# Product keys: the next pair's queries and score parts made inside this pair's attention

## The chip, the cores and the metric

The kernel runs on all 8 cores of one Trainium2 chip as one program; each core computes its own part of the output from the full input, and no core waits for another. The time is the device time of the slowest core in microseconds (us). Engines are named as in the profile: PE (TensorE matmul), PEld (its weight load), DVE (VectorE), ACT (ScalarE), POOL (GpSimd), SP (SyncE, which only issues DMAs here). PSUM has 8 banks of 512 float32 columns.

## The reference, cut to what matters

The program is a four-layer audio tower. The change touches one stage of the third layer, an attention whose keys and values come from a product-key memory, with 8 heads.

```python
def _pk(x, Wq_pk, pk_keys):
    q = (x @ Wq_pk).reshape(b, n, 2, 8, 32).transpose(2, 0, 1, 3, 4)
    sim = einsum('pbnhd,pkhd->pbnhk', q, pk_keys)      # 64 scores on each of two sides
    scores, idx = top_k(sim, 16)                       # best 16 of each side
    score = all 16 x 16 sums of the two sides
    final_scores, pk_idx = top_k(score, 16)            # best 16 of the sums
    return softmax(final_scores), indices
q = (x @ Wq).reshape(b, n, 8, 64) * 64 ** -0.5
kv_scores, indices = _pk(x, Wq_pk, pk_keys)
k = einsum('bnhk,bnhkd->bnhd', kv_scores, keys_table[indices])
v = einsum('bnhk,bnhkd->bnhd', kv_scores, values_table[indices])
out = causal softmax attention of q, k, v in each head, then @ Wo
```

The kernel gathers nothing. For each token it ranks the two sides, takes the middle between the 16th and the 17th best sum as a cut, and then goes through all 64 x 64 key sums on PE: what lies above the cut gets its exponential, everything else 0, and the product with the table is a matmul.

## The kernel before, in words

A core works on one sequence of 744 tokens (6 tiles of 124). `product_keys` (L2387) handles the 8 heads as 4 pairs, one call of `key_pair(g)` (L2275) for each. A pair is written out by hand in three stages; nothing is planned automatically, each engine runs its instructions in the order of the program and waits on semaphores, and each `block()` ends with all engines meeting.

**Prologue** (`key_scores`, L2200). PE makes the queries of both heads (four matmuls of 372 columns, L2212), turns the cuts (six transposes, L2215), makes the side queries of the next pair (two matmuls, L2218), and multiplies the queries with the side keys (eight matmuls, L2227). A float32 matmul shows as two records. ACT and DVE copy each result out of PSUM; each score part is written by ACT and corrected by DVE (`SPLIT`, L2245 and L2261). SP copies the parts between partitions, four DMAs for each of the four units (L2270, L2272). PE waits for the last correction before the loop begins.

**Loop** (`key_pair`, L2303 to L2385, the same block). 128 steps: PE spreads a pair of key scores (L2317), ACT takes exponentials (L2343), DVE keeps what is above the cut (L2373), PE multiplies with the table three steps later (two records, L2333). A unit has 32 steps and needs the copied parts from its step 16. Spread over the steps, DVE ranks the sides of the next pair (`rank_sides`, `rank_pairs`), POOL adds the candidates, PE and ACT make the side scores tile by tile (L2057, L2064). The last pair does this too, for nobody.

**Attention** (`softmax_attention`, L644). 12 tiles of queries in a software pipeline over `i` from 0 to 15: PE does `scores(i)` (L693, L697), `turn(i-2)` (L708), `weigh(i-3)` (L728) and `unturn(i-4)` (L737); DVE does the row maximum, `take(i-3)` (L777) and, at `i` = 10 and 16, `finish` (L784 to L791); ACT the exponentials (L838) and the copies of turned tiles (L830). Here too, at `i` = 5 and 8, DVE makes the cut and the totals for the next pair (`cut` L2123, `cut_totals` L2135), and SP loads the tables and weights of the next pair. `keep` (L411) issues idle matmuls on a tile of zeros; there is one of 5 matmuls at `i` = 1 and one of 11 at the end.

Ahead of the first pair run: a block that projects the side queries (`project`, L601), `first_cuts` (L2155), in which DVE ranks the sides of all six tiles while PE has little to do, and a block that fills constants (DVE L2407 to L2411, POOL L2400) beside 41 idle matmuls.

Of the kernel before, what the change touches and what calls it, by code (L numbers as in the profile page):

```python
# [45 lines left out]
L = P * NT  # L46
# [39 lines left out]
LOWEST = -3.0e38  # L86
PI_DOWN = 3.1415925
# [56 lines left out]
def layout(i):  # L144
# [120 lines left out]
    for l in range(DEPTH):  # L265
# [20 lines left out]
        "jobs_ready", "jobs_done", "maxima_placed", "rows_cleared_0", "rows_cleared_1"]  # L286
# [30 lines left out]

class Tower:

    def __init__(self, nc, ctx, where, dram):  # L320
# [10 lines left out]
        self.arrived = ctx.enter_context(nc.semaphore("weights_arrived"))  # L331
        self.PS = ctx.enter_context(nc.psum_tensor("psum", [128, 8 * 512], F32))
# [311 lines left out]
    def softmax_attention(self, units, scale, causal, loads=None, n_loads=0, own=False, values=(), cuts=False):  # L644
# [27 lines left out]
        sums = lambda u: self.RS[:, 8 * (u % 2):8 * (u % 2) + nt]  # L672
        with self.block() as block:
            if loads is not None:
                @block.sync
                def _(sp):
                    if values:
                        sp.wait_ge(s["values_ready"], 2)
                    loads(sp)
                    sp.wait_ge(s["loaded"], n_loads)  # L680

            @block.tensor
            def _(pe):
# [75 lines left out]
                self.keep(pe, 1.2, 0)  # L759

            @block.vector
            def _(dve):
# [30 lines left out]
                for i in range(N + 5):  # L793
# [5 lines left out]
                    if i == 5 and cuts:  # L799
                        self.cut(dve, link)  # L800
                    if i == 8 and cuts:
                        self.cut_totals(dve, link)
                    if 0 <= i - 3 < N:
                        take(i - 3)
                    if 0 <= i - 5 and (i - 5) % nt == nt - 1:
                        finish((i - 5) // nt)
                    if 0 <= i - 2 < N and late[i - 2]:
                        g = i - 2
                        dve.wait_ge(s["turned"], n_late(g + 1))
                        if g >= 3:  # L810
                            dve.wait_ge(s["pv_ready"], g - 2)
                        dve.tensor_copy(PT[g % 3][:, 4 * P:keys(g) * P], T(1)[0:P, 0:(keys(g) - 4) * P])\
                           .then_inc(s["turned_d"], 1)

            @block.scalar
            def _(act):
                self.tables(act, ACT.Exp)
                for i in range(N + 2):
# [3 lines left out]
                    if i == 7 and cuts:  # L822
                        self.cut_exponentials(act)
                    if i >= 2:
# [6 lines left out]
                    if i < N:  # L831
# [1303 lines left out]
    def cut_totals(self, dve, link):  # L2135
# [12 lines left out]
        link(dve.tensor_copy(total, high))  # L2148
# [6 lines left out]
    def first_cuts(self):  # L2155

        self.project([("c", self.CW8[0][:, 0:4 * PKD], self.XT[:, 0:L], self.QP, None)])
        with self.block() as block:
            @block.tensor
            def _(pe):  # L2160
                for t in range(NT):
                    self.side_scores(pe, t, self.CW8[0], self.bank(7))

            @block.scalar
            def _(act):
                self.tables(act, ACT.Exp)
                for t in range(NT):
                    self.copy_sides(act, t, self.bank(7))
                self.cut_exponentials(act)

            @block.vector
            def _(dve):
                steps = RankSteps(self.s["rank_steps"])
# [6 lines left out]
                dve.wait_ge(self.s["pairs_ranked"], NT)  # L2180
                link = self.chain(dve, self.s["step_dve"])
# [4 lines left out]
            def _(pool):  # L2186
                for t in range(NT):
                    self.candidates(pool, t)

    def load_cuts(self, sp, g, i, sem):  # L2190

        sp.dma_start(self.CW8[i], self.dram["cut_weights"][bass.ds(g, 1)].rearrange("o p c -> (o p) c")).then_inc(sem, 16)

    def load_heads(self, sp, g, sem):

        for j in range(2):
            sp.dma_start(self.TABLES[j], self.dram["tables"][bass.ds(2 * g + j, 1)].rearrange("o p c -> (o p) c")).then_inc(sem, 16)
            sp.dma_start(self.HWH[j], self.dram["head_weights"][bass.ds(2 * g + j, 1)].rearrange("o p c -> (o p) c")).then_inc(sem, 16)

    def key_scores(self, block):  # L2200

        s = self.s
        QM = [self.C1, self.C2]
        units = [(j, h) for j in range(2) for h in range(2)]
        cols = lambda h: slice(EVEN[h][0], EVEN[h][0] + EVEN[h][1])
        width = lambda h: EVEN[h][1]
        part = lambda u, x: self.SPLIT[:, u, x, 0:width(u % 2)]
        X = lambda u, x: self.bank(4 * x + u)[0:128, 0:width(u % 2)]
        @block.tensor
        def _(pe):  # L2210
            for u, (j, h) in enumerate(units):
                pe.matmul(self.bank(4 + u)[0:128, 0:width(h)], self.HWH[j][:, 0:2 * D], self.XT[:, cols(h)],  # L2212
                          start=True, stop=True).then_inc(s["prod_ready"], 1)
            for t in range(NT):
                last = pe.transpose(self.bank(t // 4)[0:6, P * (t % 4):P * (t % 4) + P], self.CUT[:, t, :], self.w("ident")[0:P, 0:P])  # L2215
            last.then_inc(s["turned"], 1)
            for h in range(2):
                pe.matmul(self.bank(2 + h)[:, 0:width(h)], self.CW8[1][:, 0:4 * PKD], self.XT[:, cols(h)],  # L2218
                          start=True, stop=True).then_inc(s["keys_turned"], 1)
            pe.wait_ge(s["turned_a"], 2)  # L2220
            pe.wait_ge(s["turned_d"], 2)
# [645 lines left out]
```

## Time and profile before

| what | value |
|---|---|
| median of 3 runs | 1814.9 us (1813.24 to 1816.94) |
| profiled execution, its own time | 1814.92 us |
| span of its slowest core (core 3) | 1813.4 us (all cores 1801.0 to 1813.4) |
| busy shares of the span | PE 87%, DVE 60%, ACT 42%, POOL 6% |
| mean granted TensorE clock | 0.943 on core 3, 0.946 on both dies |
| product-key stage on core 3 | 861.9 us to about 1539.3 us |

All times are microseconds on core 3 from the start of its span. The profiled execution is within 0.02 us of the median, so sums made on its spans can be put against the median directly; 1.5 us of its time lie outside the span. PEclk 1.00 is the upper level of the clock (2.4 GHz), 0.50 the lower (1.2 GHz).

### The profile page before, as it was taken

To read this page: it belongs to the slowest core of one execution; us is meant where nothing else is said; L and a number is where in the kernel's file an instruction comes from. 1 tells how busy PE (TensorE), PEld (TensorE's weight loads), DVE (VectorE), ACT (ScalarE), POOL (GpSimd) and SP (SyncE) were. 2 spreads that over 40 slices of the span, in tenths; PEclk is the share of its full clock that TensorE was granted. 3 is DMA by queue.
4 is the path that set the end of the run, shared out by engine and by line. 5 is a ranking of instruction groups with operands and counts; after the bars stand their busy time and mean duration, and the time that the engine had idled before them with its cause. 6 is when DMAs were issued, how large, how long until landed. Compare 5 with 4: busy or idle time off the path is not lost. (4 is left out here: it accounts for less than half of the span.)

```text
span 1813.4 us, 32392 instructions; the slowest of 8 cores (1801.0 to 1813.4 us)
## 1 busy us (share of the span) xinstructions
PE 1581.7 (87%) x8858; PEld 1123.4 (62%) x8858; DVE 1089.9 (60%) x3541; ACT 757.8 (42%) x1494; POOL 109.8 (6%) x352
## 2 busy tenths in 40 slices
PE   7889998899996899978299989989998998877888
PEld 4666775676676555576166656666665666656755
DVE  6656445645445654254778768857976885544544
ACT  3246513225521344513056546645654663333232
POOL 2100010200011000000201001100100110000200
PEclk9999989999988888889599999999999999999998
DMA  6300000000003100000010030021012003100000
GB/s 164 86 1 2 1 1 1 1 1 1 1 1 105 76 1 1 1 1 1 1 35 1 28 116 3 1 111 35 1 56 90 1 2 116 60 12 12 1 1 3
DMA packets 15445, 51.49 MB, mean 28 GB/s; under 512 B 2696, under 2 KB 7688, under 8 KB 13480
## 3 DMA queue, kind: packets, MB, share of 16 engines
q1 hardware_dynamic: 15272, 49.42, 8.7%
q8 instruction: 80, 1.31, 0.3%
q14 instruction: 93, 0.76, 0.1%
HBM read 43.12 MB, written 0.10 MB: 24 GB/s over the span
## 5 line engine op out<-in xcount | busy, mean ns | idle before, releaser
L2333 PE MATMUL psum<-hidden,tables 128*128 128x372 f32 x1024 | 403.9, 478 | 2.0 <-DVE hidden L2373 2.0
L414 PE MATMUL psum<-nothing_bf,ident_bf 124*124 124x248 bf16 x2455 | 312.4, 287 | 83.9 <-PEq L399 79.4
L414 PEld LDWEIGHTS psum<-nothing_bf,ident_bf 124*124 124x124 bf16 x2455 | 287.1, 146 | 102.9 <-issue 100.4
L2343 ACT ACTIVATE hidden<-psum 128x372 f32<-128x372 f32 x512 | 245.8, 482 | 169.7 <-PE psum L2317 154.1
L2317 PE MATMUL psum<-score_parts,pair_of_keys 128*128 128x372 f32 x512 | 308.7, 607 | 0.0
L2373 DVE SCALAR_TENSOR_TENSOR hidden<-psum,hidden 128x372 f32<-128x372 f32 x512 | 270.1, 539 | 60.5 <-ACT hidden L2343 56.5
L2333 PEld LDWEIGHTS psum<-hidden,tables 128*128 128x128 f32 x1024 | 183.4, 190 | 66.0 <-issue 6.8
L2317 PEld LDWEIGHTS psum<-score_parts,pair_of_keys 128*128 128x128 f32 x512 | 97.0, 190 | 59.8 <-issue 0.6
L408 ACT ACT_TABLE_LOAD x47 | 60.3, 1283 | 111.8 <-PEq L399 111.8
L1744 DVE TENSOR_TENSOR expert_hidden<-expert_hidden,psum 128x372 f32<-128x372 f32 x144 | 71.4, 542 | 50.5 <-ACT expert_hidden L1730 50.4
L1730 ACT ACTIVATE expert_hidden<-psum,weights_sequences 128x372 f32<-128x372 f32 x144 | 72.7, 571 | 44.6 <-PE psum L1674 44.5
L1274 DVE TENSOR_REDUCE block_maxima<-psum 124x4 f32<-124x496 f32 x96 | 53.7, 604 | 32.9 <-PE psum L1175 24.2
L769 DVE TENSOR_REDUCE neg_max_of_part<-psum 124x1 f32<-124x744 f32 (+4 forms) x66 | 42.9, 649 | 49.6 <-PE psum L697 43.6
L1674 PE MATMUL psum<-token_parts,mixture_weight_parts 128*128 128x372 f32 x288 | 70.1, 345 | 2.1 <-PEq L399 2.0
L2112 POOL TENSOR_TENSOR pair_candidates<-best_of_side 124x32 f32<-124x32 f32 (+4 forms) x150 | 27.3, 215 | 603.9 <-DVE best_of_side L2077 603.9
L838 ACT ACTIVATE probs<-psum,neg_max_of_part 124x744 f32<-124x744 f32 (+4 forms) x66 | 43.2, 655 | 47.6 <-DVE neg_max_of_part L770 41.1
L1674 PEld LDWEIGHTS psum<-token_parts,mixture_weight_parts 128*128 128x128 f32 x288 | 48.5, 188 | 21.6 <-issue 21.6
L830 ACT ACTIVATE probs_t_of_part<-psum 124x496 f32<-124x496 f32 (+1 forms) x66 | 32.7, 495 | 62.7 <-PE psum L708 62.0
L1692 PE MATMUL psum<-expert_hidden,weights_sequences 128*64 128x372 f32 x288 | 53.8, 490 | 0.5 <-DVE expert_hidden L1744 0.5
L1172 PE MATMUL psum<-head_keys,head_queries 128*124 128x496 f32 (+3 forms) x128 | 45.2, 409 | 6.7 <-DMA head_queries<-zero_rows 4.5
L693 PE MATMUL psum<-picked_kv,attention_queries 128*124 128x512 f32 (+6 forms) x128 | 46.3, 465 | 4.2 <-PEq L399 4.2
L2083 DVE MATCH_REPLACE8 side_scores<-best_of_side,side_scores 124x64 f32<-124x64 f32 x240 | 47.5, 208 | 0.0
(515 smaller groups left out, 2455.1 us busy)
## 6 DMA issues: line engine op xcount, KB each, us to landing
tables<-in_tables SPq DMA_DIRECT2D x10, 2048.0 KB, 13.5
windows<-in_x SPq DMA_DIRECT2D x12, 504.0 KB
score_parts<-score_parts SPq DMA_DIRECT2D x64, 93.0 KB, 2.2
key_head_weights<-in_head_weights SPq DMA_DIRECT2D x10, 288.0 KB, 13.6
layer_weights<-in_layers SPq DMA_DIRECT2D x5, 480.0 KB, 4.4
tables<-in_pack_late SPq DMA_DIRECT2D x1, 1872.0 KB, 7.1
weights_own<-in_pack_own SPq DMA_DIRECT2D x1, 1692.0 KB, 10.8
expert_hidden<-in_mixture SPq DMA_DIRECT2D x1, 1152.0 KB, 15.5
```

The costliest lines, as they stand in the source:

```text
L408: act.preload_act_table(func)
L414: pe.matmul(self.bank(bank)[0:P, 0:2 * P], self.identb[:, :], self.still[:, :], start=True, stop=True)
L1274: dve.tensor_reduce(BM(n)[:, a, 4 * h:4 * h + size[h]], B[0:P, 0:size[h] * P].rearrange("p (b c) -> p b c", c=P), AX.X, ALU.max).then_inc( ...
L1674: last = pe.matmul(U(n), wt, src[:, cols(h)], start=(k == 0), stop=(k == 1))
L1692: pe.matmul(O(h)[D * c:D * c + D], out_w(e, c), G(n), start=(e == 0 and c == 1), stop=(e == experts - 1), skip_group_check=True).then_inc( ...
L1730: act.activation(G(n), U(n), ACT.Gelu, bias=hidden_bias(e, c)).then_inc(s["hidden_act"], 1)
L1744: dve.tensor_tensor(G(n), G(n), B(n // 2), ALU.mult).then_inc(s["hidden_used"], 1)
L2083: last = dve.match_replace(out=sides[:, g], in_to_replace=v16[:, g, 8 * r:8 * r + 8], in_values=sides[:, g], imm_value=LOWEST)
L2317: pe.matmul(Z(n), self.PICK[:, 128 * (c % 8):128 * (c % 8) + 128], self.SPLIT[:, u, c // 8, 0:width(u)], start=True, stop=True).then_inc(s ...
L2333: pe.matmul(KV(u), self.TABLES[u // 2][:, 128 * c:128 * c + 128], PK(m), start=(c == 0), stop=(c == NC - 1)).then_inc(s["pv_ready"], 1)
L2343: act.activation(E(n), Z(n), ACT.Exp).then_inc(s["exp_ready"], 1)
L2373: dve.scalar_tensor_tensor(PK(n), Z(n), 0.0, E(n), ALU.is_gt, ALU.mult).then_inc(s["picked"], 1)
```

## The change

- The prologue becomes 16 numbered jobs (`PairJobs`, `pair_job`, `pair_job_act`, `pair_job_dve`): 0 to 3 queries, 4 and 5 side queries, 6 and 7 turned cuts, 8 to 15 score parts. In the attention of pair g, PE issues the jobs of pair g+1 at the end of pipeline steps 1 to 14 (`NEXT_STEPS`), in one PSUM bank (bank 3, later also 0 and 1: `NEXT_BANKS`); a job waits until ACT and DVE have emptied the bank of the job before it.
- `cut` and `cut_totals` move from steps 5 and 8 to steps 2 and 5.
- Both `keep` calls of the attention go where a pair follows.
- The queries and head weights get a second buffer (in `PT` and `KT`). Head weights, cut weights and the first table of the next pair are loaded in the loop, the second table in the attention; the waits are on semaphores that are never cleared.
- The copies between partitions are issued at the start of the loop's stretch (units 1 to 3; for the first pair all four), unit 0 in the attention.
- For the first pair, the projection, the queries, the constants (ACT instead of DVE) and six memsets on POOL (before: two, and two on DVE) go into `first_cuts`, followed by a `keep` of 46 matmuls on PE that starts when the ranking is done. A block `first_scores` does jobs 6 to 15, with a `keep` of 14 matmuls. The block of constants goes.
- The last pair makes no side scores, rankings, cuts or loads; the last but one makes no side queries.

```diff
+NEXT_STEPS = {1: [0], 2: [1], 3: [2], 4: [3], 5: [4], 6: [5], 7: [6], 8: [7], 9: [8], 10: [9], 11: [10], 12: [11, 12], 13: [13, 14], 14: [15]}
+NEXT_BANKS = [3] * 11 + [0, 1, 3, 0, 1]
@@ softmax_attention, PE
                     if i == 1:
-                        self.keep(pe, 0.6, 5)
+                        if following is None:
+                            self.keep(pe, 0.6, 5)
                         make_values()
...
                         unturn(i - 4)
-                self.keep(pe, 1.2, 0)
+                    for k in NEXT_AT.get(i, ()) if following is not None else ():
+                        self.pair_job(pe, following, jobs, k)
+                if following is None:
+                    self.keep(pe, 1.2, 0)
@@ softmax_attention, DVE
-                    if i == 5 and cuts:
+                    if i == 2 and following is not None:
                         self.cut(dve, link)
-                    if i == 8 and cuts:
+                    if i == 5 and following is not None:
                         self.cut_totals(dve, link)
+                    for k in NEXT_AT.get(i - 1, ()) if following is not None else ():
+                        if k >= 8:
+                            self.pair_job_dve(dve, jobs, k)
                     if 0 <= i - 3 < N:
                         take(i - 3)
...
+                    for k in NEXT_AT.get(i, ()) if following is not None else ():
+                        if k < 8:
+                            self.pair_job_dve(dve, jobs, k)
@@ softmax_attention, ACT, at the end of each step
+                    for k in NEXT_AT.get(i, ()) if following is not None else ():
+                        self.pair_job_act(act, following, jobs, k)
@@ pair_job (PE)
+        before = jobs.earlier(k)
+        if before is not None:
+            if jobs.act(before):
+                pe.wait_ge(s["jobs_done_a"], jobs.act(before))
+            if jobs.dve(before):
+                pe.wait_ge(s["jobs_done_d"], jobs.dve(before))
@@ first_cuts, PE
+                pe.wait_ge(s["pairs_ranked"], NT)
+                self.keep(pe, 5.0, 6)
@@ key_pair, loop
-            self.key_scores(block)
+            @block.sync
+            def _(sp):
+                self.copy_parts(sp, range(4) if g == 0 else range(1, 4))
+                if more:
+                    self.load_head_weights(sp, g + 1, self.heads_here)
+                    self.load_cuts(sp, (g + 2) % (PKH // 2), self.cuts_here)
+                    sp.wait_ge(s["pv_ready"], 2 * NC)
+                    self.load_table(sp, g + 1, 0, self.tables_here[0])
...
-                pe.wait_ge(s["second_part"], 8)
                 for n in range(N + ahead):
-                    if tile_at(n + 4) is not None:
+                    if more and tile_at(n + 4) is not None:
@@ key_pair, attention
+        def loads(sp):
+            self.load_table(sp, g + 1, 1, self.tables_here[1])
+            sp.wait_ge(s["jobs_done_d"], jobs.dve(9))
+            self.copy_parts(sp, range(1))
```

## Rows read from the trace of the kernel before

**Rows 1.** Windows of core 3: second pair's attention, next prologue, its loop's middle and start.
```profile
core 3: us, PE busy (x) PEld busy (x) DVE busy (x) ACT busy (x) POOL busy (x), PEclk, DMA share, GB/s
1189.31:1225.61 36.30, 31.45 (x236) 22.79 (x237) 18.80 (x59) 14.42 (x38) 0.00 (x0) 1.00 0.37 139
1225.61:1237.97 12.36, 9.87 (x35) 5.59 (x35) 8.60 (x16) 7.61 (x16) 0.00 (x0) 1.00 0.16 36
1088.00:1188.00 100.00, 100.00 (x377) 68.29 (x375) 86.35 (x346) 59.95 (x129) 9.32 (x54) 1.00 0.01 2
...
1084.00:1088.00 4.00, 4.00 (x17) 2.77 (x16) 3.72 (x16) 2.33 (x5) 0.00 (x0) 1.00 0.61 147
```

**Rows 2.** Timeline, PE: prologue from the attention's end to the loop; [idle before <-releaser].
```profile
1223.12 0.40 PE L737 MATMUL psum<-weights_first,out_turned 128*124 128x64 f32 x2 [0.25 <-DVE out_turned L777]
...
1225.61 2.74 PE L2212 MATMUL psum<-xt_of_part,key_head_weights 128*128 128x372 f32 x8 [0.92 <-PEq L399]
1228.18 0.80 PE L2215 MATMUL psum<-weights_first,pair_cut 124*6 124x124 f32 x6
1228.82 1.42 PE L2218 MATMUL psum<-xt_of_part,cut_weights 128*128 128x372 f32 x4
1231.30 5.24 PE L2227 MATMUL psum<-hidden_of_part,key_head_weights 128*128 128x372 f32 x16 [1.06 <-ACT side_queries L2241]
1237.97 0.67 PE L2057 MATMUL psum<-cut_weights,side_queries 128*124 128x256 f32 x2 [1.43 <-DVE score_parts L2261]
```

**Rows 3.** Timeline, DVE and ACT: cut totals, end of the last `finish`, turned cuts copied.
```profile
1209.12 0.35 DVE L2142 TENSOR_REDUCE pair_cut<-best_pairs 124x12 f32<-124x192 f32 x1
...
1211.02 0.17 DVE L2148 COPY pair_cut<-stat_of_part 124x12 f32<-124x12 f32 x1
...
1224.65 0.56 DVE L791 TENSOR_TENSOR h<-sq,h 124x384 f32<-124x384 f32 x1
...
1229.08 1.04 ACT L2238 ACTIVATE hidden_of_part<-psum 4x496 f32<-4x496 f32 x2 [0.16 <-PE psum L2215]
1230.03 0.56 ACT L2239 ACTIVATE total_parts<-psum 6x496 fp32r<-6x496 f32 x1
```

**Rows 4.** Timeline, PE: where PE stood idle inside the second pair's attention.
```profile
1211.87 0.86 PE L728 MATMUL psum<-probs_t_of_part,second_v 124*64 124x124 f32 x12 [1.65 <-DVE out_turned L777]
...
1216.27 0.40 PE L737 MATMUL psum<-weights_first,out_turned 128*124 128x64 f32 x2 [1.36 <-DVE sq L789]
```

**Rows 5.** Windows of core 3 with the granted clock (columns as in Rows 1).
```profile
903.53:907.00 3.47, 3.47 (x17) 3.47 (x18) 3.38 (x4) 0.00 (x0) 2.17 (x2) 0.50 0.00 0
907.00:910.00 3.00, 2.77 (x26) 2.54 (x24) 2.05 (x5) 0.00 (x0) 0.00 (x0) 0.99 0.00 0
...
924.00:927.50 3.50, 2.99 (x7) 1.82 (x6) 2.52 (x9) 1.71 (x5) 0.00 (x0) 0.52 0.62 149
...
794.00:798.00 4.00, 4.00 (x24) 4.00 (x23) 2.95 (x8) 1.06 (x2) 0.00 (x0) 0.57 0.01 4
```

**Rows 6.** Timeline, PE: the idle time ahead of the dip at 794.
```profile
793.60 5.66 PE L414 MATMUL psum<-nothing_bf,ident_bf 124*124 124x248 bf16 x36 [1.97 <-PEq L399]
```

**Rows 7.** Timeline, PE: loop steps around one tile of side scores.
```profile
1105.17 0.79 PE L2333 MATMUL psum<-hidden,tables 128*128 128x372 f32 x2
...
1105.96 0.79 PE L2333 MATMUL psum<-hidden,tables 128*128 128x372 f32 x2
...
1107.19 0.79 PE L2333 MATMUL psum<-hidden,tables 128*128 128x372 f32 x2
```

**Rows 8.** Timeline, all engines: ahead of the first pair.
```profile
864.29 1.28 ACT L408 ACT_TABLE_LOAD   x1 [0.98 <-PEq L399]
...
898.58 0.33 DVE L2095 MAX8 best_pairs<-pair_candidates 124x8 f32<-124x52 f32 x2
...
903.53 6.25 PE L414 MATMUL psum<-nothing_bf,ident_bf 124*124 124x248 bf16 x41 [22.78 <-PEq L399]
903.90 2.17 POOL L2400 MEMSET attention_queries<- 64x744 f32 x2 [7.41 <-ACTq L399]
...
910.07 2.74 PE L2212 MATMUL psum<-xt_of_part,key_head_weights 128*128 128x372 f32 x8 [0.30 <-PEq L399]
```

More of the change, by code:

```diff
@@ L315, in wait, with __init__, ready, act @@
             engine.wait_ge(self.sem, self.last[row])
+class PairJobs:
+    ACT = [1, 1, 1, 1, 1, 0, 3, 0] + [1] * 8
+    DVE = [1, 1, 1, 1, 0, 1, 0, 3] + [1] * 8
+    def __init__(self, jobs, banks):
+        self.jobs, self.banks = jobs, banks
+    def ready(self, k):
+        return self.jobs.index(k) + 1
+    def act(self, k):
+        return sum(self.ACT[i] for i in self.jobs[:self.ready(k)])
+    def dve(self, k):
+        return sum(self.DVE[i] for i in self.jobs[:self.ready(k)])
+    def bank(self, k):
+        return self.banks[self.jobs.index(k)]
+    def earlier(self, k):
+        before = [i for i in self.jobs[:self.ready(k) - 1] if self.bank(i) == self.bank(k)]
+        return before[-1] if before else None
 class Tower:
@@ L817, in _ @@
                 self.tables(act, ACT.Exp)
-                for i in range(N + 2):
+                for i in range(N + (4 if following is not None else 2)):
                     if i == 2 and values:
@@ L2202, in key_scores, with load_table, pair_job @@
+    def load_table(self, sp, g, j, sem):
+        sp.dma_start(self.TABLES[j], self.dram["tables"][bass.ds(2 * g + j, 1)].rearrange("o p c -> (o p) c")).then_inc(sem, 16)
+    def pair_job(self, pe, g, jobs, k):
         s = self.s
[L2203 to L2221, printed above, removed]
-            pe.wait_ge(s["keys_copied"], 2)
-            for u, (j, h) in enumerate(units):
-                pe.wait_ge(s["queries_copied"], u + 1)
-                pe.wait_ge(s["attention_queries_copied"], u + 1)
-                for x in range(2):
-                    pe.matmul(X(u, x), self.HWH[j][:, (3 + 2 * x) * D:(5 + 2 * x) * D], QM[j][:, cols(h)],
-                              start=True, stop=True).then_inc(s["scores_ready"], 1)
@@ L2264, in _ @@
[L2264 to L2273 removed]
+        bank = self.bank(jobs.bank(k))
@@ new lines, in pair_job, with pair_job_act @@
+        last.then_inc(s["jobs_ready"], 1)
+    def pair_job_act(self, act, g, jobs, k):
+        s = self.s
+        if not PairJobs.ACT[k]:
+            return
+        bank = self.bank(jobs.bank(k))
+        cols = lambda h: slice(HALF * h, HALF * h + HALF)
+        act.wait_ge(s["jobs_ready"], jobs.ready(k))
+        if k < 4:
+            j, h = divmod(k, 2)
+            act.activation(self.AQ[g % 2][j][0:D, cols(h)], bank[0:D, 0:HALF], ACT.Copy).then_inc(s["jobs_done_a"], 1)
+        elif k == 4:
+            act.activation(self.QP[:, cols(0)], bank[:, 0:HALF], ACT.Copy).then_inc(s["jobs_done_a"], 1)
+        elif k == 6:
+            for rows, n in ((self.C1, 4), (self.C2, 4), (self.TOTALS, 6)):
+                act.activation(rows[0:n, 0:4 * P], bank[0:n, 0:4 * P], ACT.Copy).then_inc(s["jobs_done_a"], 1)
+        else:
+            u, x = divmod(k - 8, 2)
+            act.activation(self.SPLIT[:, u, x, 0:HALF], bank[0:128, 0:HALF], ACT.Copy).then_inc(s["jobs_done_a"], 1)
@@ L2355, in _ @@
             def _(pool):
-                for t in range(NT):
+                for t in range(NT if more else 0):
                     self.candidates(pool, t)
```

242 lines of the change are left out of this document (146 added, 96 removed).

## The prediction

> **What bounds the kernel now.** I read the spans and clocks of the cores first (all within 0.7%, clocks alike, so core 3 stands for the rest), then stretches of the product-key stage as windows, then the timelines of PE, DVE and ACT at the seams. The chain view is empty here, so which wait ends last is read from the idle times in the timelines. In the loop PE is busy 100 of 100 us [rows 1]: a step takes 0.79 us, which is PE's work, and nothing done on another engine moves it. The attention takes 36.3 us, of which PE is busy 31.45, DVE 18.8, ACT 14.4: PE is nearly the bound, with a few holes [rows 1]. The prologue takes 12.36 us, PE busy 9.87; here nothing overlaps anything else [rows 1, 2]. So the prologue is not 12 us of idle time. It is 10 us of PE work, and moving it into a stretch that PE nearly fills wins only holes.
>
> **A pair that is followed by another (three times).**
> Removed: the prologue, from L2212 at 1225.61 to the loop's first matmul at 1237.97, 12.36 us [rows 2]. The other prologues have the same length.
>
> Added on PE: 14 matmuls of 372 columns, 28 records. Eight records take 2.74 us and sixteen 5.24, so a record in a stream costs (5.24 - 2.74)/8 = 0.3125 and 28 cost 8.75 [rows 2]; with six transposes, 0.80, that is 9.5 us. Below, it could be less only by what falls into holes.
>
> Holes filled: `cut_totals` holds DVE from 1209.12 to 1211.2 [rows 3], `take` behind it is late, and PE waits 1.65 us [rows 4]. At its new place, step 5, PE has its job, the widest scores (step 6) and a turn in front of the matmul that needs that `take`, over 4 us: I take the 1.65 as gone. The hole of 1.36 before `unturn(6)` [rows 4] stays, since the job comes behind it in PE's order; DVE has job 8 ahead of `take` there, +0.35. `cut`, five dependent operations, now stands at step 2 ahead of the copy that `weigh(0)` needs: about 1.4 us on DVE against 0.8 of cover, +0.6. The first `keep` goes: 5 matmuls at 0.107, -0.55 [rows 5]. Small waits in the thin tail (0.16 to 0.26 each) are filled, -0.4. Together 9.5 - 1.65 + 0.35 + 0.6 - 0.55 - 0.4 = 7.85.
>
> One bank: job k waits for ACT and DVE to empty job k-1. A round trip is bounded by the 1.43 us between the last score part and its correction [rows 2]. Steps are over 2 us apart, and what PE does in between hides it: nothing. Without that cover 13 waits of up to 1.4 us would show, 18 us a pair; that is a rival.
>
> The tail: job 15 ends just ahead of the last `unturn`. DVE has its correction to make before the last `finish`: 1.43 after the matmul, where `unturn` needs 0.4. That puts `finish` off by about 0.85. The second `keep` ran beside `finish`, so its going wins no time.
>
> Net before the clock: 12.36 - 7.85 - 0.85 = 3.65 us won.
>
> The clock: before, PE was idle 0.92 us between that `keep` and L2212 [rows 2]. Now it is idle from the last `unturn` over the correction, `finish` (its last operation ends at 1225.21, 1.7 after the last `unturn` [rows 2, 3]) and the block's end, 0.4: 0.85 + 1.7 + 0.4 = 2.95 us, followed by the thin start of the loop. After 1.97 us of idle time the granted clock was 0.57 for the next 4 us; and the first pair's loop, after a hole of 1.43 and its thin start, ran at 0.52 from 924.0 to 927.5 [rows 5, 6]. So I count one such dip at each loop's start. At the lower level half of 3.4 us of work is lost, 1.7; part falls into waits, so 1.5. Below it is nothing, as with the longer holes of the attention that had no dip. Net 2.15 us a time.
> The Trainium skill's page "TensorE: Matmul & The Clock Gate", section "Why this matters for your kernels", speaks against this change too: it warns of idle stretches of PE between bursts of matmuls, after which the array goes back to half its rate. By that rule the three dips stand in the sum, as they do by the rows; without it the sum would be 1791.1.
>
> The last of the three makes no side queries: four records fewer, 1.25, so 3.4. Sum of the three: 2.15 + 2.15 + 3.4 = 7.7 us.
>
> Its other side, DMAs: 12 copies (the first time 16) are issued as the loop begins, and the first unit's are needed at step 16, 16 x 0.79 = 12.7 us in, a later unit's 25 us after that. Before, all 16 were through 7 us after the loop's start, though the issues began in the prologue; now they may take twice that for the last unit. The loads that follow them on SP's queue delay none of them. The loop ran full (17 records in 4 us, no less dense than 377 in 100) with a DMA share of 0.61 beside it [rows 1]: a table loaded inside the loop costs nothing. Above: a tenth of a step for as long as it loads, 2 us a time.
>
> **The last pair.** Six tiles of side scores leave the loop. A step with one takes 1.23 instead of 0.79 [rows 7]: 6 x 0.44 = 2.6 us. With the cut gone, the hole of 1.65 goes. 4.3 us. The ranking that leaves DVE was hidden.
>
> **Ahead of the first pair.** The projection loses its own block. The table load, which began at 864.29 because the block did, now begins when ACT's copy is done, about 0.65 earlier [rows 8]. ACT's added copies and constants lie under a ranking of 33 us that DVE sets. POOL's six memsets at 1.09 are 6.5 us from 861.9 on and end at 868.4; the first candidates are wanted near 870. Without that cover they cost up to 6.5.
> After the ranking ends, at 898.9 [rows 8]: the `keep` of 46 starts cold. Before, 17 matmuls took 3.47 us and the next ran at 0.107 [rows 5]; 46 take 3.47 + 29 x 0.107 = 6.6. It ends later than the cuts (which took until 903.1), so it sets the time. Then the block's end 0.45, the transposes 0.75, three ACT copies with their wait 1.85 (1.5 busy [rows 3]), job 8 to the last correction 6.67 (1231.30 to 1237.97 [rows 2]), and a block's end 0.45: 16.8 us, the loop begins at 915.7. Before it began 12.36 after 910.07, at 922.4. 6.7 + 0.65 = 7.3 us. A dip here may go (the new `keep` of 14 covers the last hole) or come at the jobs (2.3 us of holes around the transposes): kept as it was, +-1.5.
>
> **Sum.** 1814.9 - 7.7 - 4.3 - 7.3 = 1795.6 us. The profiled execution (1814.92) is the median, so nothing is shifted.
>
> **Rivals.**
> 1. Seams stay warm, jobs hide better. The loops start without dips, 3 x 1.5, and the two waits I added do not show, 3 x 0.95: 1788. For it: pairs 2 to 4 had no dip at the loop's start. Against: they had 0.92 us idle there, not 2.95.
> 2. The attention stretches further: ACT and DVE, given 7.6 and 8.6 us of the prologue's work [rows 1], sit in the dependent row maximum, exponential, turn, and each of some ten steps grows by 0.2 to 0.3. 3 x 2.7 us: 1804. For it: DVE's order is strict and jobs stand ahead of `take`. Against: DVE would be at 27 of 44 us.
> 3. Slower: the one bank. If each job exposes its round trip of 1.4 us, 13 waits a pair make 18 us, 54 in all: 1850. It decides from 6.5 us a pair on (19.3/3), a third of the trip. Against: a step gives 2 us between a job and the next.
> 4. No gain because the holes are not filled and the start is not shorter (POOL late, a dip at the jobs): 12.36 - 9.5 - 0.95 - 0.85 - 1.5 is about 0 a pair, and the start wins 1: about 1809 with the last pair's 4.3; with a table load that slows the loop, 1815.
>
> **How the numbers follow.** Forecast 0.56, rival 1 0.16, rival 2 0.17, rival 3 0.04, rival 4 0.07. The forecast's own range is 1791 to 1800. The range reaches from rival 1's side, 1787, to just past rival 2, 1806; outside lie rivals 3 and 4 and the ends. A measurement here tells 0.2%, 3.6 us, from no change. Slower holds rival 3 and a corner of 4: 0.05. Same, the rest of 4: 0.04. Faster 0.91.
>
> **What would show it.** In the new profile: between loops no stretch without L2333 longer than some 47 us (before 36.3 + 12.4 = 48.7, after 36.3 + 7.85 + 0.85 = 45.0, and 1.5 of it again at the loop's start); a granted clock near 0.5 for some 3 us as each loop begins; no wait of `weigh` for `take` behind `cut_totals`; PE's waits in front of a job under 0.3 us; the first loop beginning near 915.7; the last loop 2.6 us shorter. I am wrong if PE waits for DVE or ACT ahead of the jobs, if loops begin at full clock, or if the `keep` of 46 is not what ends last ahead of the first pair.

## The result: 17.4 us faster, about 1%

| | before | changed |
|---|---|---|
| median | 1815.92 us (4 runs) | 1798.53 us (4 runs) |
| profiled execution, its own time | 1814.92 us | 1797.16 us |
| span of core 3, the slowest in both | 1813.4 us | 1795.5 us |

The ratio is 0.989, with a 95% interval from 0.9857 to 0.9922. Forecast were 1795.6 us, 19.3 less than before; 17.4 came (17.8 between the two profiled executions). One of the four runs of the changed kernel above, at 1842.67 us, was disturbed on one die: it is in the median, where the other three have 1797.63 us, and in no ratio. In a second comparison, beside other runs of the kernel before, the changed kernel stood at 0.987 (0.9836 to 0.9903).

The page of the changed kernel: the header, the busy shares, and the slices of PE and of its clock.
```profile
span 1795.5 us, 31918 instructions; the slowest of 8 cores (1788.5 to 1795.5 us)
...
PE 1580.7 (88%) x8813; PEld 1120.1 (62%) x8813; DVE 1056.1 (59%) x3281; ACT 761.3 (42%) x1497; POOL 102.4 (6%) x302
...
PE   7989998899996799978399989999998998788787
...
PEclk9989989999998888889799999999999999999978
```
The shares have hardly moved, and nothing on the page says where 18 us went. The stretches of the stage do. Each is cut at its first matmul, in the timeline of PE on core 3.

| core 3, us | before | changed | difference |
|---|---|---|---|
| stage start to first loop | 60.57 | 54.26 | -6.31 |
| loop 1 | 109.76 | 108.30 | -1.46 |
| attention 1 with what follows, to loop 2 | 48.84 | 44.87 | -3.97 |
| loop 2 | 108.28 | 109.75 | +1.47 |
| attention 2, to loop 3 | 48.66 | 45.92 | -2.74 |
| loop 3 | 108.30 | 110.79 | +2.49 |
| attention 3, to loop 4 | 48.86 | 43.67 | -5.19 |
| loop 4 | 108.29 | 107.81 | -0.48 |
| attention 4 | 36.26 | 34.50 | -1.76 |
| all other work of the span | | | about 0 |

These add to -17.95 us, and the spans differ by 17.9. The rest (-0.77 ahead of the stage, +0.8 behind it) holds no edit.

Windows of the changed kernel, core 3 (columns as in [rows 1]): attention 1, loop 2, four stretches at a low clock, attention 4, the first 17 matmuls of the new `keep`, and loop 1.
```profile
1023.65:1068.52 44.87, 39.21 (x254) 26.65 (x255) 26.81 (x75) 21.96 (x54) 0.00 (x0) 1.00 0.16 56
1068.52:1178.27 109.75, 108.21 (x400) 73.61 (x401) 92.28 (x366) 63.98 (x138) 9.33 (x54) 0.98 0.12 38
...
1070.00:1074.00 4.00, 3.50 (x8) 2.15 (x8) 2.98 (x11) 1.81 (x5) 0.00 (x0) 0.57 0.54 128
1210.00:1214.00 4.00, 4.00 (x20) 2.61 (x19) 1.62 (x5) 1.52 (x4) 0.00 (x0) 0.57 0.04 9
1224.00:1228.00 4.00, 3.81 (x9) 2.64 (x10) 1.63 (x7) 1.88 (x5) 0.00 (x0) 0.50 0.45 107
...
1381.00:1385.00 4.00, 4.00 (x10) 2.62 (x11) 1.44 (x3) 0.96 (x2) 0.00 (x0) 0.59 0.51 122
1486.46:1520.96 34.50, 31.37 (x236) 22.75 (x237) 16.67 (x47) 14.15 (x37) 0.00 (x0) 1.00 0.01 2
898.21:901.68 3.47, 3.47 (x17) 3.47 (x18) 2.07 (x10) 0.36 (x1) 0.00 (x0) 0.50 0.00 0
915.35:1023.65 108.30, 106.75 (x400) 72.80 (x401) 92.00 (x366) 64.08 (x138) 9.33 (x54) 1.00 0.14 42
```
Loops 1 and 2 have the same instructions. The one without a stretch at 0.57 takes 108.30, the one with it 109.75. At the start of loop 2 the clock is low for about 3.5 us, at the start of loop 3 for about 7 (1224 to 1231), at the start of loop 4 for about 7 (1377.5 to 1384.5), and there is one drop of about 3.5 us inside attention 2 at 1210, which nothing at that place in the kernel before had. All eight cores have these four drops; core 7 has one more, in attention 3, and the one in attention 2 lasts longer there.

PE's timeline, core 3, ahead of loop 1 and then in attention 1: the places where PE waits ([idle before <-releaser]).
```profile
898.21 7.40 PE L446 MATMUL psum<-nothing_bf,ident_bf 124*124 124x248 bf16 x46 [16.14 <-DVE best_pairs L2140]
905.91 0.80 PE L2312 MATMUL psum<-weights_first,pair_cut 124*6 124x124 f32 x6 [0.30 <-PEq L431]
908.34 5.24 PE L2319 MATMUL psum<-hidden_of_part,key_head_weights 128*128 128x372 f32 x16 [1.63 <-ACT total_parts L2338]
913.41 1.65 PE L446 MATMUL psum<-nothing_bf,ident_bf 124*124 124x248 bf16 x14
915.35 0.67 PE L2102 MATMUL psum<-cut_weights,side_queries 128*124 128x256 f32 x2 [0.30 <-PEq L431]
...
1033.06 0.43 PE L761 MATMUL psum<-probs_t_of_part,v_of_part 124*64 124x124 f32 x4 [0.60 <-DVE probs_t_of_part L852]
...
1054.47 0.40 PE L770 MATMUL psum<-weights_first,out_turned 128*124 128x64 f32 x2 [1.88 <-DVE sq L826]
...
1057.94 0.86 PE L2319 MATMUL psum<-hidden_of_part,probs_t_of_part 128*128 128x372 f32 x2 [0.34 <-DVE score_parts L2363]
...
1065.43 0.40 PE L770 MATMUL psum<-weights_first,out_turned 128*124 128x64 f32 x2
1068.52 0.67 PE L2102 MATMUL psum<-cut_weights,side_queries 128*124 128x256 f32 x2 [2.69 <-PEq L431]
```
In the attention only three waits longer than 0.3 us are left behind its start, and then the hole at its end. Attentions 1 to 3 all end with this hole of 2.69 us. The releaser "PEq" is the block's end, so DVE's timeline says what was late: the correction of job 15, and behind it the last `finish`.
```profile
1066.10 0.60 DVE L2363 SCALAR_TENSOR_TENSOR score_parts<-score_parts,weights_shared,psum 128x372 fp32r<-128x372 f32 x1 [0.81 <-ACT score_parts L2341]
...
1067.57 0.56 DVE L828 TENSOR_TENSOR h<-sq,h 124x384 f32<-124x384 f32 x1
```

### The profile page after: what moved, and what is told of

Its sections match the earlier page's. It is cut to its first block and busy times, and to the rows that moved or that the text cites. A ratio compares the mean times of both kernels' runs of the same rounds, so it can differ in the third digit from the quotient of the medians.

```text
span 1795.5 us, 31918 instructions; the slowest of 8 cores (1788.5 to 1795.5 us)
## 1 busy us (share of the span) xinstructions
PE 1580.7 (88%) x8813; PEld 1120.1 (62%) x8813; DVE 1056.1 (59%) x3281; ACT 761.3 (42%) x1497; POOL 102.4 (6%) x302
## 5 line engine op out<-in xcount | busy, mean ns | idle before, releaser
L446 PE MATMUL psum<-nothing_bf,ident_bf 124*124 124x248 bf16 x2426 | 306.3, 286 | 79.3 <-PEq L431 58.6
L446 PEld LDWEIGHTS psum<-nothing_bf,ident_bf 124*124 124x124 bf16 x2426 | 281.9, 145 | 98.8 <-issue 96.3
L2444 PE MATMUL psum<-score_parts,pair_of_keys 128*128 128x372 f32 x512 | 312.3, 614 | 2.7 <-PEq L431 2.7
L1231 PE MATMUL psum<-head_queries,head_keys 128*124 128x496 f32 x84 | 43.6, 540 | 3.1 <-DMA head_queries<-maxima_turned 1.6
L2157 POOL TENSOR_TENSOR pair_candidates<-best_of_side 124x32 f32<-124x32 f32 (+4 forms) x120 | 21.8, 215 | 413.5 <-DVE best_of_side L2122 413.5
L982 POOL TENSOR_TENSOR probs_t_of_part<-probs_t_of_part,weights_shared 124x124 f32<-124x124 f32 x48 | 23.5, 495 | 380.5 <-ACT probs_t_of_part L908 365.4
```

The source lines that it names most:

```text
L446: pe.matmul(self.bank(bank)[0:P, 0:2 * P], self.identb[:, :], self.still[:, :], start=True, stop=True)
L2444: pe.matmul(Z(n), self.PICK[:, 128 * (c % 8):128 * (c % 8) + 128], self.SPLIT[:, u, c // 8, 0:width(u)], start=True, stop=True).then_inc(s ...
```

## The experiments

The profile left these open: whether the hole of 2.69 us is what lowers the clock at the loops, what that costs, and how much of the gain is work hidden in the attention, and how much is only the last pair's shorter loop and the new start. Line numbers of kernels with an edit differ by up to two from those of the changed kernel. "The tail run" below is the first of them. Single runs are read by the stretches of core 3, not by the total: the total has the start of the stage in it, which moved by 13.5 us between executions (the keep behind the ranking began between 887.54 and 901.05 on core 3), without an edit ahead of it.

### PE kept busy through the hole at the seam

```diff
                 if following is None:
                     self.keep(pe, 1.2, 0)
+                else:
+                    self.keep(pe, 2.6, 2)
```


> 24 idle matmuls (keep of 2.6 us, PSUM bank 2) are put back behind the last unturn wherever a pair follows; nothing else changes. Theory (the clock fell because PE stood idle 2.69 us at each seam): PE's idle time ahead of the loops falls under 0.6 us, loops 2 to 4 begin at full clock and take 108.3 us again instead of 109.8 to 110.8, and the one inside the third attention goes or stays by chance; 4 to 7 us faster than the changed kernel, about 1792. Rival (the dips come from the holes inside the attention or from elsewhere): the dips stay where they were, same time, or slower by what the idle matmuls hold up, at most 1 us.

Measured: 1794.27 us (6 runs), ratio to before 0.9858 (0.9826 to 0.989). PE's timeline and windows on core 3: the seam, attention 1, loop 2, loop 2's start, a drop inside attention 3, and loop 4.
```profile
1060.36 2.70 PE L446 MATMUL psum<-nothing_bf,ident_bf 124*124 124x248 bf16 x24
1063.36 0.67 PE L2104 MATMUL psum<-cut_weights,side_queries 128*124 128x256 f32 x2 [0.30 <-PEq L431]
```
```profile
1018.34:1063.36 45.02, 41.75 (x278) 29.10 (x279) 26.80 (x75) 22.00 (x54) 0.00 (x0) 1.00 0.17 56
1063.36:1171.66 108.30, 106.75 (x400) 72.82 (x401) 92.10 (x366) 64.10 (x138) 9.33 (x54) 1.00 0.13 39
1065.00:1069.00 4.00, 3.49 (x14) 2.47 (x14) 3.88 (x18) 2.61 (x7) 0.00 (x0) 1.00 0.56 133
...
1355.00:1359.00 4.00, 4.00 (x19) 2.36 (x17) 1.60 (x5) 1.52 (x4) 0.00 (x0) 0.57 0.00 0
1369.94:1475.67 105.73, 104.18 (x388) 70.59 (x389) 70.88 (x132) 62.60 (x132) 0.00 (x0) 1.00 0.05 12
```
The idle matmuls delay the seam by 0.15 us and all three drops at the loops are gone, on all eight cores (24 seams; in the changed kernel all 24 had one). Loops 2 and 3 are back at 108.30, loop 4 at 105.73: won are 1.45, 2.49 and 2.08 us, 6.0 in all. The hole makes the drop, and the drop costs more than the 1.5 us I had for each. Attention 2 wins 1.0 us with its drop gone, attention 3 loses 1.4 to a new one at 1355, behind its hole of 1.88; so it is on seven of eight cores, and the eighth has its drop in attention 2. From the first attention's start to the last's it is 457.33 us instead of 462.81, so 5.5 us, as expected. The DMA share at the loop's start is 0.56 in this fast loop too, so the DMAs issued there cost nothing.

Loop 4 against loop 3, both at full clock, also gives the price of the last pair's side scores: 108.30 - 105.73 = 2.57 us, forecast 2.6.

### The last pair makes its side scores again

```diff
-                    if more and tile_at(n + 4) is not None:
+                    if tile_at(n + 4) is not None:
...
-                for t in range(NT if more else 0):
+                for t in range(NT):
```
(and the same for ACT, DVE and POOL, as in the kernel before)

> The last pair's loop again makes six tiles of side scores, ranks them and adds candidates, for nobody. Theory (PE-bound loop, each tile 0.44 us): the last loop grows by 2.6 us against the changed kernel, nothing else moves. Rival (the ranking on DVE held the loop too): it grows by more than 3.5 us. Second rival (the side scores lay in PE's shadow): no change.

Measured: 1807.0 us, one run. Its loop 4 takes 112.78 us on core 3, against 107.81: +5.0, more than the 2.6. The windows at its start say why.
```profile
1367.00:1371.00 4.00, 3.12 (x8) 2.23 (x8) 1.41 (x4) 1.53 (x5) 0.00 (x0) 0.50 0.35 81
1371.00:1375.00 4.00, 4.00 (x9) 2.58 (x9) 2.79 (x16) 1.31 (x3) 0.00 (x0) 0.50 0.49 118
1375.00:1379.00 4.00, 4.00 (x13) 2.54 (x13) 2.04 (x7) 1.45 (x4) 0.00 (x0) 0.76 0.39 91
```
The same hole of 2.69 us stands ahead of it, but the clock stayed low until 1377, about 10 us and not 7. With 108.30 for such a loop at full clock, this drop cost 4.5 us, and 5.0 = 2.57 + (4.5 - 2.1). All eight cores show it so (loop 4 takes 112.76 to 112.83 us), thus the longer drop comes with the edit and not by chance; by which step of it is open. The size passes the mark set for the rival, more than 3.5 us, but the ranking on DVE isn't the cause: loop 3 of the tail run has that ranking too and takes 108.30. So this run can't price the side scores by themselves; the tail run could. The rest of the total's difference lies in core 2, whose mean clock was 0.937, with four drops of 7 to 10 us in the stage.

### All jobs behind the attention

```diff
-NEXT_STEPS = {1: [0], 2: [1], ... 14: [15]}
-NEXT_BANKS = [3] * 11 + [0, 1, 3, 0, 1]
+NEXT_STEPS = {15: list(range(16))}
+NEXT_BANKS = [0, 1, 2, 3, 4, 5, 0, 1, 2, 3, 4, 5, 0, 1, 2, 3]
```


> All 16 jobs are issued behind the last step of the attention instead of in steps 1 to 14, in six banks; all else is as in the changed kernel. This takes the overlap away and leaves the other parts. Theory (the overlap is worth what it fills: holes of 1.65 us and the prologue's own waits, less the waits it brings): the stretch from attention start to the next loop grows from 44.9 to about 48 us, 3 x 3 = 9 to 11 us slower than the changed kernel, about 1808, still faster than the kernel before by the first and the last pair. Rival (PE's matmuls cost the same anywhere, overlap is worth nothing, all gain comes from the first and last pair): same as the changed kernel.

Measured: 1810.23 us (10 runs), ratio 0.9947 (0.9916 to 0.9977). PE's timeline, core 3:
```profile
1055.25 0.80 PE L2312 MATMUL psum<-weights_first,pair_cut 124*6 124x124 f32 x6
1057.68 2.74 PE L2319 MATMUL psum<-hidden_of_part,probs_t_of_part 128*128 128x372 f32 x8 [1.64 <-ACT total_parts L2338]
...
1066.03 1.18 PE L2102 MATMUL psum<-cut_weights,side_queries 128*124 128x256 f32 x2 [3.11 <-PEq L431]
```
The jobs are the same, but the 1.64 us around the cut's transposes and a hole of 3.11 stand open again. The stretches from attention to loop take 47.54, 47.89 and 46.29 us: longer by 2.67, 1.97 and 2.62. Loops 2 to 4 are longer by 0.74, 0.30 and 0.75. Together 9.05 us between the two points, as expected. So of the change's gain some 7.3 us is work put into the attention's holes (net of the drop of 1.0 us in attention 2, which this kernel doesn't have). The other parts (a start that is 6.3 us shorter, the last pair's 4.3) remain without it.

### A shorter keep ahead of the first pair

```diff
-                self.keep(pe, 5.0, 6)
+                self.keep(pe, 3.2, 6)
```


> The idle matmuls behind the ranking ahead of the first pair are cut from 46 to 29. Theory (this row of idle matmuls, not the cuts, ends last there): the block ends some 1.9 us earlier and the first loop starts that much earlier after the ranking's end (17.0 us in the changed kernel, about 15.1 here), as the clock is already up after 17 of them. Rival (the cuts end last): no change. Second rival: with less of them the clock falls again in the score parts, and the gain is given back.

Measured: 1793.64 us, one run, and a slowest core within the spread of the tail run's, so the total says nothing. PE's timeline, core 3:
```profile
896.66 5.56 PE L446 MATMUL psum<-nothing_bf,ident_bf 124*124 124x248 bf16 x29 [16.13 <-DVE best_pairs L2140]
...
904.96 6.86 PE L2319 MATMUL psum<-hidden_of_part,key_head_weights 128*128 128x372 f32 x16 [1.64 <-ACT total_parts L2338]
...
913.60 0.67 PE L2102 MATMUL psum<-cut_weights,side_queries 128*124 128x256 f32 x2 [0.30 <-PEq L431]
```
The keep is 1.84 us shorter, the first score parts 1.62 us longer (6.86 for 5.24), because the clock fell behind the transposes. From the keep's start to the loop it takes 16.94 us against 17.14, so on this core cutting it wins 0.2 us of the 1.8. Five of the eight cores show this. On cores 1, 4 and 7 the clock didn't fall there: the score parts took 5.24 us, and keep to loop 15.3 us, as the theory had it. So the keep of 46 does set the time ahead of the first pair, as the prediction had it, and the second rival is right on five cores. The three that won lost it again: they took 467.9 us from the first attention's start to the last's, where core 3 took 462.9, with more and longer drops.

### Without the second keep ahead of the first pair

```diff
-                self.keep(pe, 1.5)
```


> The changed kernel without its second keep-busy stretch ahead of the first pair (the 14 small matmuls, 1.65 us, that TensorE runs from 913.41 while VectorE corrects and copies the last first-pair score part). Nothing else changes. Theory (the clock): TensorE waits for VectorE there in any case, so loop 1 starts as long after the first score job as in the changed kernel (915.35 - 908.34 = 7.0 us), but behind a hole of about 1.9 us, and its first matmuls fall to the lower clock: loop 1, 108.30 us in the changed kernel, becomes about 109.8 us, as before's was with its dip (109.76). Rival: the stretch only delays the loop; then loop 1 starts up to 0.3 us sooner, stays at 108.3 us, and nothing is lost.

Measured: 1801.14 us, one run. PE's timeline and a window, core 3:
```profile
911.16 5.24 PE L2319 MATMUL psum<-hidden_of_part,key_head_weights 128*128 128x372 f32 x16 [1.64 <-ACT total_parts L2338]
918.00 0.67 PE L2102 MATMUL psum<-cut_weights,side_queries 128*124 128x256 f32 x2 [1.60 <-PEq L431]
```
```profile
919.00:923.00 4.00, 3.58 (x10) 2.03 (x8) 2.49 (x9) 2.30 (x6) 0.00 (x0) 0.56 0.64 148
```
The loop starts 6.84 us behind job 8 instead of 7.01, then runs at the low clock from 919.5 to 926.3 and takes 111.27 us instead of 108.30. The size missed (expected 109.8), since the drop lasted about 7 us. But only three of the eight cores (2, 3 and 7) show a drop there; on the other five, behind the same hole of 1.60 us, loop 1 takes 108.3 us and nothing is lost, as the rival had it. So a hole of 1.60 us can let the clock fall and needn't; the second keep costs 0.17 us and takes the risk away.

### The job ahead of the step's last matmul

On top of the tail run's keep:

```diff
+                    for k in NEXT_AT.get(i, ()) if following is not None else ():
+                        self.pair_job(pe, following, jobs, k)
                     if 0 <= i - 4 < N:
                         unturn(i - 4)
-                    for k in NEXT_AT.get(i, ()) if following is not None else ():
-                        self.pair_job(pe, following, jobs, k)
```


> The changed kernel with the stretch of keep-busy matmuls at the end of each attention (as in the tail run), and with the next pair's job of a step issued on TensorE ahead of that step's last matmul (the one that waits for the finished head), instead of behind it. Theory: the hole of 1.88 us ahead of that matmul, where VectorE finishes the unit, has a pair of score matmuls (0.69 us) to fill it, so it shrinks to 1.2 us, and the drop to the lower clock behind it, which the second attention has in the changed kernel (1210 to 1214) and the third in the tail run (1355 to 1359), is gone: from 45.0 us from attention start to loop start to about 44.3 us in each, 2 us over three attentions and 1 us from the dip. Rival: the chain through VectorE sets the pace there; the correction of the job then stands ahead of the reciprocal and the division on VectorE, the hole keeps its length less nothing, and the attention stays at 45.0 us or grows by the 0.6 us of the correction.

Measured: 1794.94 us, one run; 44.97, 44.83 and 43.56 us from attention to loop. PE's timeline, core 3:
```profile
1056.38 0.86 PE L2321 MATMUL psum<-hidden_of_part,probs_t_of_part 128*128 128x372 f32 x2 [0.93 <-DVE score_parts L2365]
1057.32 0.40 PE L770 MATMUL psum<-weights_first,out_turned 128*124 128x64 f32 x2
...
1060.15 0.86 PE L2321 MATMUL psum<-hidden_of_part,probs_t_of_part 128*128 128x372 f32 x2 [0.69 <-DVE score_parts L2365]
```
The hole of 1.88 is gone, but the time isn't: the job now waits 0.35, 0.93 and 0.69 us for DVE to empty the bank, 1.97 in all. The rival was right on the length, since DVE's chain sets the pace there; the theory was right on the clock, with no drop in any attention of this run. Three short holes leave the clock up where one of 1.88 let it fall. The other cores bear this out: none of the 24 attentions of this run (three on each of eight cores) has a drop, and eight of the tail run's 24 have.

### The cut one step later

On top of the tail run's keep:

```diff
-                    if i == 2 and following is not None:
+                    if i == 3 and following is not None:
                         self.cut(dve, link)
```


> The tail run's kernel with the copy of the pair's cut taken one step later in the attention (step 3 in place of step 2). Theory: the hole of 0.60 us at the third step (TensorE waits for the copy of the turned weights, which stands behind that copy on VectorE) goes, and nothing appears at step 3, where VectorE has more slack; attention start to loop start 45.02 us to about 44.4 us. Rival: VectorE is as full at step 3, and the hole moves there: 45.0 us stays.

Measured: 1790.61 us, one run. PE's timeline, core 3, attention 1:
```profile
1029.62 0.86 PE L2304 MATMUL psum<-xt_of_part,kt_of_part 128*128 128x372 f32 x2 [0.15 <-issue]
...
1050.46 0.40 PE L770 MATMUL psum<-weights_first,out_turned 128*124 128x64 f32 x2 [1.88 <-DVE sq L828]
```
The wait of 0.60 is gone and none came in its place: 44.27 us from attention 1 to loop 2, 0.75 less than in the tail run. The other two attentions took 45.55 and 45.73 us, with drops of about 3.5 and 7 us behind their holes of 1.88; six of the eight cores have none in the third and take 43.0 there.

### Both tables loaded in the attention

On top of the tail run's keep:

```diff
-                    sp.wait_ge(s["pv_ready"], 2 * NC)
-                    self.load_table(sp, g + 1, 0, self.tables_here[0])
...
+            self.load_table(sp, g + 1, 0, self.tables_here[0])
```


> The tail run's kernel with both tables of the next pair loaded behind the loop, in the attention, where the changed kernel loads the first of them already inside the loop. Nothing is left out. Theory (the transfers are hidden): loops 108.3 us, attention start to loop start 45.0 us and the loop's first table matmuls all as in the tail run, within 0.2 us. Rival (a transfer is late or takes bandwidth from the attention's own loads): the loop's first table matmul waits for a DMA, or the attention's first scores do, by 0.5 us or more in each pair, 1.5 us or more in all.

Measured: 1793.8 us, one run. Attention to loop 45.02, 44.92 and 45.07 us, loops 108.29, 108.30 and 105.74: the tail run's numbers to 0.02. The tables' place is free in either way; this rival is out.

### Three edits together, and the changed kernel again

The keep at the seam, the job ahead of `unturn` and the later cut, in one kernel:

> The changed kernel with three things together: the keep-busy stretch at the end of each of the first three attentions, the next pair's job issued ahead of the last matmul of its step, and the copy of the cut one step later. Theory (TensorE's clock at the seams and the hole at the finish are what is left): loops of 108.3, 108.3 and 105.7 us behind the first; attention start to loop start 44.3, 44.1 and 42.9 us for the three (the 44.97, 44.83 and 43.56 us with the job first, less 0.7 us each for the cut), no drop of the clock from loop 2 to the last attention; from the first attention's start to the last's 450 us, against 462.8 us in the changed kernel; the kernel 8 to 12 us faster than the changed kernel on the same chip. Rival: the copy of the cut, once later, stands ahead of what the job-first order waits for, and the two gains do not add: 451.5 us or more between the same two points, no more than the tail run's gain.

Measured: 1787.58 us (5 runs), ratio to before 0.9812 (0.9779 to 0.9845).

> The changed kernel itself, once more, on the same chip and beside the same runs of the kernel before as the run with the three edits. Nothing is changed. Theory: the gain is one of the code, so 0.989 of before within the interval of the first comparison (0.9857 to 0.9922), and the same drops of the clock at the same three loop starts. Rival: the gain was the luck of where the clock fell; then the ratio leaves that interval and the drops lie elsewhere.

Measured: 1798.17 us (5 runs), 0.987 (0.9836 to 0.9903), with low clock on core 3 from 1068 to 1072, 1208 to 1212, 1222 to 1229 and 1375 to 1383, and 462.73 us from the first attention's start to the last's. Seven of eight cores of the first profile show these four drops, and no other, within 1 us of the same place in the stage, and so do seven of eight here. So they repeat with the code. But they hang on what lies ahead: the shorter keep moved them on three cores.

Windows of the kernel with three edits, core 3: attention 1 and loop 2.
```profile
1021.04:1065.18 44.14, 41.65 (x278) 28.96 (x279) 26.95 (x75) 22.09 (x54) 0.00 (x0) 1.00 0.17 58
1065.18:1173.49 108.31, 106.75 (x400) 72.80 (x401) 92.07 (x366) 64.10 (x138) 9.34 (x54) 1.00 0.12 39
```
The three attentions take 44.14, 44.00 and 42.74 us, the loops 108.31, 108.29 and 105.74, each within 0.2 us of its expectation. From the first attention's start to the last's it is 453.22; the 450 in the expectation was added up wrong (its own terms give 453.6), so its bound of 451.5 for the rival decides nothing. What decides is the sum of the gains: with the job first it was 455.69, and the later cut takes 2.47 more off, 0.8 an attention, as it did alone (0.75). They add, and the rival is out. No drop is left between loop 1 and attention 4, on any core. That is 9.5 us less than the changed kernel between the same two points and 10.6 us less in the medians of the same chip (1785.28 to 1789.7 us, against 1795.36 to 1801.14): this version beats both kernels.

## Why the prediction was right, and where it missed

**The attention takes in the prologue: right.** Forecast 45.0 us from attention to loop, 43.75 for the third; measured 44.87, 45.92 (1.0 of it a drop of the clock) and 43.67. PE's busy time grew from 31.45 [rows 1] to 39.21, by 7.8: the 9.5 us of jobs less the 16 idle matmuls. The wait of 1.65 behind the totals [rows 4] is gone; the cut's 0.60 is there as forecast; the hole ahead of `unturn(6)` went from 1.36 to 1.88, by 0.52 where I had 0.35.

**One bank hides its round trip: right.** One job waited, 0.34 us. This is rival 3 at nothing. Rival 2, steps that stretch, is out as well, with three waits in the whole attention.

**The seam: right.** Forecast 2.95 us idle, measured 2.69 each time, with correction and `finish` in the order given.

**The clock: right mechanism, the term too small.** Three dips of 1.5 us were in the sum, 4.5. Measured are 1.45, 2.49 and 2.08 at the loops, and 1.0 inside attention 2: 7.0. Two things failed. I priced each dip with some 3.5 us at the low clock, and two of three lasted about 7. And I let the longer holes of the attention go free because they had done nothing before; the one I had made half a us longer (1.88) now let the clock fall. The length alone does not explain that: attention 1 before had a hole of 1.83 without a drop. The tail run shows the first, by taking the cause away; the run with the job ahead of `unturn` shows the second, as no attention drops once that hole is broken up. Against this, the drop in loop 1 [rows 5] went, 1.46 won, which I had left open within 1.5.
The Trainium skill's page "TensorE: Matmul & The Clock Gate", section "A second HAM failure mode: psum-queue depth-cycling", tells of a kernel whose PE idles briefly between groups of matmuls and swings between the two rates. The drop inside attention 2 agrees in kind: PE had no hole there longer than 1.87 us. Three holes of at most 0.93 us in its place brought no drop.

**Ahead of the first pair: 6.3 us for 7.3.** The table load did win its time: the first ranking operation of DVE began 3.53 us behind the stage's start instead of 4.21. But the ranking then took 33.44 us instead of 32.84, so 0.6 of the 0.65 is gone again. What failed is the cover: DVE sets this stretch, as I had it, but something that I added beside it made it longer. These lines show DVE's first new wait, and the end of POOL's six memsets:
```profile
864.21 1.37 POOL L2269 MEMSET probs_t_of_part<- 64x744 f32 x2
865.69 0.09 DVE L2128 MATCH_VALUE_LOAD side_scores<-best_of_side,side_scores 124x8 f32 x1 [0.46 <-DVE best_of_side L2126]
```
The added copies of ACT, which I had called hidden, are not the cause: the second tile's side scores were copied at 867.22, and DVE wanted them at 868.68. But the wait of 0.46 ends 0.10 us after POOL's last memset does, on all eight cores, and in the kernel before POOL did nothing there. That the memsets hold DVE up fits this and hasn't been tested. (They took 4.1 us and not 6.5, so the candidates were not late.) A second new wait of 0.23, late in the ranking, is unexplained.
The keep of 46 took 7.40 us for my 6.6: the clock rose 4.8 us after its start, and not 3.5 as in the kernel before. The steps behind it took 0.4 less than I had, and the keep began 0.14 behind the ranking's end. The loop began at 915.35, near the 915.7 of my list, but by luck: my own sum, with the 0.65 for the table load, gives 915.05, and all that lies ahead of the stage came 0.77 us sooner by itself.

**The last pair: right.** 2.57 for 2.6 in the loop, 1.76 for 1.65 in the attention.

So of 19.3 forecast, 17.9 came in the span: 2.5 lost on dips and 1.0 at the start, 1.5 won in loop 1; what lies ahead of the stage (0.8 won) and behind it (0.8 lost) cancels, and all other terms together came out 0.6 better. Rival 1, warm seams, did not come by itself, as all three loops fell; the idle matmuls bring about its part on the clock. Rival 4 falls with the experiment that put the jobs behind the attention: the holes were filled.

## What to carry to other kernels

Moving a serial prologue into a stage that PE nearly fills wins the holes on both sides, not the prologue: count the added PE records against the waits that they fill, and look for the operation that is now last at the seam. When a seam grows a hole, price the clock's fall with it, at more than the shortest drop, and then put idle matmuls into the hole: 24 of them cost 0.15 us and won 2 us a seam here. Break one long hole into shorter ones even where their sum stays: it wins nothing in the chain, but the clock stayed up in all 48 attentions of the two kernels that did so. And read drops on all eight cores: what core 3 shows alone can be the case on three of them.

## What the runs showed of the hardware

- Granted clock behind a hole on PE, on all eight cores. Behind the 2.69 us at the seam it fell 24 times of 24 in the changed kernel, and not once with 24 idle matmuls in the hole. Behind 1.88 us inside the attention it fell 9 times of 24 in the changed kernel and 8 of 24 in the tail run, behind 1.60 us ahead of loop 1 on 3 of 8 cores, behind 1.43 us in the kernel before at loop 1 on 8 of 8 and at loops 2 to 4 never. In the two kernels whose attentions have holes of at most 0.93 us (1.04 at their start) it fell in none of 48. So the length alone doesn't decide it between 1.4 and 1.9 us; in the attentions of the kernel before, holes of 1.83, 1.65 and 1.36 us had no drop either.
- The same hole of 2.69 us led to about 3.5, 7 or 10 us at the low clock. In a loop that PE fills, drops of these lengths cost 1.4 to 1.7, 2.0 to 3.0, and 3.6 to 4.5 us: each loop less its length at full clock, 108.30 us, or 105.73 for the last pair's. Part of a drop can lie in the seam ahead of the loop.
- How long idle matmuls take to bring a cold PE up differs: the clock rose 3.5 us after the start of the keep in the kernel before and 4.8 us in the changed one, though the first 17 took 3.47 us in both. Nor does being up say how long it holds: after 29 of them (5.56 us) and the wait of 1.64 us the sixteen score records took 6.86 us on five cores and 5.24 on three, after 46 (7.40) and the same wait 5.24. On core 5 of the tail run and cores 0 and 1 of the run with the jobs behind, 46 took only 6.52, and then the records took 6.93.
